# A graph layer on one core: the fourth later near round between the aggregate's turn and the layer, and the next sign at the head of ScalarE's step

## The edit

On TensorE, near round 4 of the next tile moves from behind the layer to between the turn of the aggregate and the layer. On ScalarE, the sign of the tile six ahead moves from between the two moves of the ranks to the head of the step, behind the copy of near round 0 and ahead of the wait for the small sums.

```diff
@@ ScalarE's step
                 if a1.there:
                     copy_first_round(a1)
+                if next.there:
+                    take_sign(next)
                 if a2.there or a5.there:
                     act.wait_ge(small_in_ps, done(a5.T))
...
                 if a5.there:
                     move_ranks(a5, 0)
-                if next.there:
-                    take_sign(next)
                 if a5.there:
                     move_ranks(a5, 1)
@@ TensorE's step
                     pe.wait_ge(agg_ready, done(a0.T))
                     turn_agg(a0)
+                if a1.there:
+                    near(a1, 4)
+                if a0.there:
                     layer(a0)
                 if a1.there:
-                    near(a1, 4)
                     near(a1, 5)
                 if a2.there:
                     near(a2, 0)
```

## The program it belongs to

```python
def gnn(A, X, W, b):                     # A (8, 2048, 2048) int32, X (8, 2048, 256)
    mask = A != 0
    scores = jnp.where(mask, -jnp.arange(N, dtype=jnp.float32), -jnp.inf)
    vals, idx = jax.lax.top_k(scores, 25)
    valid = vals > -jnp.inf
    feats = jax.vmap(lambda x, i: x[i])(X, idx)
    agg = jnp.where(valid[..., None], feats, -jnp.inf).max(axis=2)
    degree = mask.sum(axis=-1)
    agg = jnp.where((degree <= 25)[..., None], jnp.maximum(agg, 0.0), agg)
    h = jnp.concatenate([X, agg], axis=-1)
    return jax.nn.relu(jnp.einsum('bnf,fo->bno', h, W) + b)

return _layernorm(x + gnn(adj, x, W, b), axis=-1)
```

## Where the time went without the edit

| what | value |
|---|---|
| median of 3 runs | 2669.07 us (2659.93 to 2672.67) |
| the profiled execution | 2663.54 us, span 2661.8 us |
| mean granted TensorE clock | 0.927 |
| TensorE matmuls busy | 2178.2 us (82%) |
| VectorE busy | 2234.7 us (84%) |
| ScalarE busy | 1909.1 us (72%) |
| GpSimd busy | 1915.0 us (72%) |
| a common step, from one flag read on ScalarE to the next | 1305.96 to 1325.85 us |

### Its profile

How to read it: one execution, slowest core, us unless ns; L and a number is a source line. 1 busy time by engine, 2 the same in 40 slices (tenths; PEclk the granted TensorE clock), 3 DMA queues, 4 the chain that set the end, 5 groups by cost and what they waited for, 6 DMA issues and landing times.

```text
span 2661.8 us, 47892 instructions
## 1 busy us (share of the span) xinstructions
PE 2178.2 (82%) x12707; PEld 1694.6 (64%) x12832; DVE 2234.7 (84%) x4807; ACT 1909.1 (72%) x3314; POOL 1915.0 (72%) x1861
## 2 busy tenths in 40 slices
PE   4888588848886688888888888867888888888896
PEld 2676466636665466666766676645676667666774
DVE  2898689858887788998887988868998988898887
ACT  7777387737776577787777877856878777777772
POOL 3775777757775777777776777757777777777775
PEclk9999799979999899999998999988999999999998
DMA  4442534443344433453334433444434444344321
GB/s 168 133 139 90 101 122 134 146 75 117 108 131 111 118 117 107 138 156 110 111 122 135 140 110 109 128 99 138 127 106 134 141 132 118 113 134 130 119 60 43
DMA packets 202512, 317.45 MB, mean 119 GB/s; under 512 B 59966, under 2 KB 85962, under 8 KB 202178
## 3 DMA queue, kind: packets, MB, share of 16 engines
q1 hardware_dynamic: 120002, 199.23, 23.3%
q0 software_dynamic: 82176, 114.59, 17.5%
HBM read 405.28 MB, written 16.78 MB: 159 GB/s over the span
## 4 chain that ended last, share of the span: by engine, by line
PE 31%; DVE 20%; ACT 20%; issue 14%; DMA 7%; POOL 6%; DVEq 1%; POOLq 0%; ACTq 0%
PE near_ps L725 15%; DVE nearest L841 10%; PE out_ps L745 10%; DMA got<-in_x,index 7%; ACT mask_t L541 6%; POOL got L457 4%; PE out_ps L681 4%; ACT val L536 3%; ACT squares L584 2%; POOL got_more L452 2%; ACT limit L519 1%; DVE hot L827 1%; DVE first_far L885 1%; DVE cand L883 1%; PE out_ps L668 1%
## 5 line engine op out<-in xcount | busy, mean ns | idle before, releaser
L457 POOL DMA_INDIRECT got<-in_x,index x1664 | 1858.6, 1117 | 641.5 <-issue 472.0
L725 PE MATMUL near_ps<-heads,hot 128*128 128x256 f32 x5920 | 1407.6, 390 | 239.6 <-DVE nearest L841 236.4
L725 PEld LDWEIGHTS near_ps<-heads,hot 128*128 128x128 f32 x5920 | 1144.1, 196 | 486.9 <-DVE nearest L841 296.2
L841 DVE TENSOR_TENSOR nearest<-near_ps,nearest 128x1024 f32<-128x1024 f32 (+2 forms) x632 | 748.8, 1185 | 151.6 <-PE near_ps L725 122.4
L572 ACT ACTIVATE got<-ones_col 128x3328 f32<-128x3328 f32 x128 | 382.5, 2988 | 0.0
L536 ACT ACTIVATE val<-z_ps,rank_col 128x1024 f16<-128x1024 f32 (+1 forms) x256 | 226.7, 885 | 139.7 <-PE z_ps L692 139.1
L501 ACT ACTIVATE flag<-out_ps 1x1 int32<-1x1 f32 x128 | 20.5, 160 | 403.8 <-PE out_ps L681 395.6
L827 DVE TENSOR_SCALAR hot<-val 127x128 f32<-127x128 f16 (+7 forms) x896 | 282.0, 388 | 0.0
L555 ACT ACTIVATE far<-val,beyond 128x128 bf16<-128x128 f16 (+7 forms) x488 | 253.7, 589 | 0.1
L541 ACT ACTIVATE mask_t<-adj_sb 128x2048 bf16<-128x2048 int32 x128 | 242.9, 1897 | 0.0
L545 ACT ACTIVATE mask_t<-mask_t 128x2048 bf16<-128x2048 bf16 x128 | 242.5, 1895 | 0.0
(11 more groups left out here) (124 smaller groups left out, 2318.8 us busy)
## 6 DMA issues: line engine op xcount, KB each, us to landing
adj_sb<-in_adj_turned SPq DMA_DIRECT2D x512, 256.0 KB
xx_sb<-in_x_both SPq DMA_DIRECT2D x128, 256.0 KB
got<-in_x,index POOLq DMA_INDIRECT x1664
out<-y SPq DMA_DIRECT2D x128, 128.0 KB
heads<-in_x_near SPq DMA_DIRECT2D x32, 384.0 KB
hot<-vacant SPq DMA_DIRECT2D x80, 12.0 KB
got_more<-in_x,index_more POOLq DMA_INDIRECT x48, 6.2
w_sb<-in_L_gnn_W SPq DMA_DIRECT2D x1, 512.0 KB, 9.9
```

The costliest lines, as they stand in the source:

```text
L457: pool.indirect_dma_start(out=to, out_offset=None, in_=x_rows, in_offset=bass.IndirectOffsetOnAxis(ap=at, axis=0), bounds_check=a.g * (N + ...
L725: mm = pe.matmul(near_ps[:, buffer_of(a, k), s - k * ROUND:s - k * ROUND + 1, :], hot[:, a.i, s * P:(s + 1) * P], heads[:, a.side, c, None ...
L841: dve.tensor_tensor(nearest[:, a.i, 0:n, :], near_ps[:, buffer_of(a, k), 0:n, :], nearest[:, a.i, 0:n, :], ALU.max).then_inc(near_taken, 1)
```

## Timing with the edit

The kernel now needs 4.1% less time.

The changed kernel takes 2562.11 us (median, 2556.11 to 2566.92), beside 2670.87 us for the kernel before in the same comparison: a ratio of 0.9594, with a 95% interval of 0.9552 to 0.9636, or 108.8 us less. The forecast was 2617 us with a range of 2580 to 2655 us, so the direction was right and the size was missed by half. The profiled executions are 99.4 us apart by their spans, 2661.8 and 2562.4 us.

What follows compares the result with a forecast made beforehand. The prediction took GpSimd's gathers to become the limit: 45 us of index waits and about 7 us for the last steps and a few gaps came off, 2669 - 52 = 2617 us, with a range of 2580 to 2655 us.

Steps and rivals of the forecast that it cites:

- The 45 us: GpSimd's 59 waits for VectorE's indices, 62.7 us in total, would shrink to the usual 0.30 us each, saving 45 us.
- The 7 us: About 7 us added to the saving for the last steps, behind the last gather, and for a few gaps.
- a ring: TensorE, VectorE and ScalarE hold one another up in a common step; two cuts would shorten it from 19.9 to about 17.8 us.
- a second gift: At TensorE's layer, granted 0.56 of its clock behind the gap: without the gap it may run at full clock.
- The closing time foreseen: A common step, 19.9 us before, could close in about 17.8 us, with VectorE's 2.12 us of waiting gone.
- the gathers are the next limit: GpSimd's 13 gathers per tile, 18.4 us a tile, do not shorten, so most of some 2 us times 128 is not reached.
- The feared case: ScalarE's sign at the step's head awaits its last adjacency piece, losing a microsecond in half the steps: about 2700 us.

## Review

### Why the prediction was right in its direction and wrong in its size

**The main cause is TensorE's clock at the layer.** Before the change, TensorE waited 1.31 us ahead of the layer for the aggregate that ScalarE moves, and behind that gap 62 of the 128 layers ran in part or in whole at the lower of the clock's two levels (1.2 GHz; the granted clock of one such window is 0.56). They took 3.0 to 4.1 us, the others 2.2 us, and a step with a slow layer 20.1 us in place of 18.5 us. With the gap filled by six matmuls whose result is made again later, and every other piece of work left in its order, 1 layer of 128 was slow and the kernel took 2584.6 us against 2669.5. That is 85 of the 109 us that the whole change gives; how the other 24 us divide, between the order of the work and the time that the six matmuls take, no run shows. The Trainium skill, in "TensorE: Matmul & The Clock Gate", section "What's actually happening", says that the array's clock knows just two states, full and half, set by how busy TensorE has been lately; the trace agrees in that the layer's groups of four matmuls take 1.03 to 1.13 us or, at the other end, 1.91 us, and mixed layers lie between.

**What failed in the sum: the room above the gathers.** The forecast took 52 us off the old time: 45 us for GpSimd's waits for a tile's first indices, and about 7 us for everything else (the last steps, behind the last gather, and a few gaps). The 45 us came: 62.7 us of waits in 59 tiles became 59 times the usual 0.30 us. The 7 us were 54 us. In four tiles GpSimd also waits for a second list of indices, of the far rows beyond the first 13; that wait, 67.5 us in all, stood in the trace before the change and was left out of the sum. It fell to 38.8 us, 28.7 us less. That fits VectorE's running further ahead (a median of 9.1 us from a written first list to its first gather, 1.5 us before), though no run took this wait apart. The time behind the last gather fell from 23.0 to 14.8 us, the start came 2.6 us earlier, the gathers' busy time fell by 6.0 us, and other gaps gave the remaining 8.8 us: 45 + 28.7 + 8.2 + 2.6 + 6.0 + 8.8 = 99.3 us, the difference of the two spans but for rounding.

**What failed in the mechanism: one slow step was taken for all.** The prediction had the three compute engines hold one another in a ring, in which VectorE's wait of 2.12 us for near round 4 was a matter of order, in a step of 19.9 us. It named the lower clock at the layer as a second gift and gave it no term. About half of the steps were of that kind. In another step of the same kernel, with the same gap but a layer at the full clock, the wait was 0.35 us, and filling the gap alone took VectorE's waits for near rounds from 122.4 to 42.5 us. Against the median of 18.1 us after the change, a slow step lost 2.0 us and a fast one 0.4 us, and the clock is most of it. The closing time foreseen, 17.8 us, was met in a step of the changed kernel (17.75 us). This misreading did not enter the forecast's sum, which went by the gathers; that its direction came out right is no evidence for the ring.

**What was right: the gathers are the next limit.** GpSimd's gathers have hardly become shorter (1.113 us each, 1.117 before), no wait for a tile's first indices is left beyond the usual 0.30 us, and the chain that ended last is 35% issue, 31% the gathers' landing and 25% GpSimd, 91% in all, where it was led by TensorE with 31%, VectorE with 20% and ScalarE with 20%. Each half of the change alone gives nearly all (round 4 alone 2572.0 us, the sign alone 2573.5 us, both 2562.1 us). When VectorE's work was made 285 us smaller in the changed kernel, only 60 us were gained, and in the profiled executions the gathers' own busy time fell by 70 us.

**What did not come: the sign held up by its load.** The feared case was a sign at the head of the step that waits for its last piece of adjacency and blocks the small reads. In the trace of the changed kernel ScalarE waits ahead of the sign for 8.1 us, once, at the start, as before.

### What to carry to other kernels

When one engine's instruction shows two durations for the same shape, split the steps by it before pricing any wait: a wait on that engine's next product can be the clock in disguise. A short gap on TensorE ahead of a chain of float32 matmuls can cost more than its own length (here 1.31 us of gap, and 1.6 us more for the step where the clock fell), so useful work, or even work thrown away, in the gap is worth trying alone. And when the next limit is a stream on another engine, add up all of that engine's gaps, the rare long ones and the tail too, to learn how much room there is.

### What the runs showed that was not expected

- In the kernel before, 113 of the 128 layers stood behind a gap of over 1 us (1.31 us in the median), and 61 of these were slow; of the other 15, one was. With the sign moved alone the gap was 0.48 us, and 2 of 128 layers were slow. With the same gap of 1.31 us, one step had a layer of 2.2 us and the next of 3.8 us. What decides between them was not tried.
- VectorE lengthens some of GpSimd's gathers. Most gathers take 1.00 us, and so do all 34 that had no VectorE work beside them. One that begins beside a maximum over far rows, where both inputs lie in SBUF, can take 1.92 us, as in this timeline of the changed kernel:

```profile
1262.92 1.22 DVE L952 TENSOR_TENSOR got<-got 128x1024 f32<-128x1024 f32 x1
...
1263.09 1.92 POOL L457 DMA_INDIRECT got<-in_x,index  x1 [0.31 <-DMA got<-in_x,index]
```

In the changed kernel the 111 gathers that began beside this maximum took 1.69 us in the mean, and 544 that began beside a near maximum, with one input in PSUM, took 1.06 us. With that far maximum cut to a quarter and two of the near maxima as well, the gathers of 1.8 to 2.05 us fell from 80 to 22 and the mean of all from 1.113 to 1.071 us. The Trainium skill, in "SBUF — State Buffer", section "Who interferes with whom", says that a VectorE instruction with two SBUF inputs contends with a GpSimd instruction that reads SBUF. The lengthened gathers agree, as they read their indices from SBUF and were issued beside such a tensor_tensor; but 39 gathers that began beside another maximum with both inputs in SBUF (L942) took 1.04 us in the mean, so two SBUF inputs alone do not tell which gather is held up. The same section says that a tensor_tensor did not stall a DMA in a probe, and infers as the reason that making descriptors needs only the write interface. Which part of the gather is held up here, the reading of indices or the making of descriptors, no run shows, so that inference is neither borne out nor refuted.
